# Row maxima stored from SBUF to SBUF, token numbers kept in the row buffers, expert bases added in the rank product, two powers in one GpSimd operation

### What is the reference?

```python
x = x + xattn(layernorm(x), ctx, ctx, Wq, Wk, Wv, Wo, lens)     # softmax over keys, masked by lens
f = layernorm(x).reshape(-1, 128)
expert = argmax(f @ centroids.T, axis=1)
alpha = sigmoid(sum(f * centroids[expert], axis=-1))
h = (f - mean(f)) * rsqrt(var(f) + 1e-5) * gamma[e] + beta[e]   # for the token's expert e
y = f + relu(h @ W1[e].T + b1[e]) @ W2[e].T + b2[e]
x = x + alpha * y + (1 - alpha) * f
```

### Which lines change?

- The turned maxima go from `mT` into the stack with two DMAs, one a batch, in place of one DMA into DRAM and a second, three slots (or two) later, from there. The order of the parts becomes batch, part, head.
- Token numbers stand as integers in the two row buffers from the start; GpSimd adds 1024 to them each time that a buffer is used again. VectorE's token counter and its cast go.
- The bases of the experts' regions come into the rank by one more product, of `ones16` with `base16`, whose row 0 holds them. VectorE's first pass over the rank is then the product with the one-hot, and the second pass goes.
- With v the variance, f_vare holds v + eps and v (1 + eps) + eps^2. One power of both gives (v + eps)^-0.5 and the other factor's power; the second factor is the product of (v + eps)^-0.5, v + eps and that power. GpSimd's five small operations become three.

```diff
-    NPL = 5
+    NPL = 3
...
-        m_parts = sb("m_parts", [P, 3, H, 2], BF16)
-        m_rest = sb("m_rest", [P, H, 2])
+        m_parts = sb("m_parts", [P, 2, 3, H], BF16)
+        m_rest = sb("m_rest", [P, 2, H])
...
-                pool.iota(token_f[:, :], pattern=[[S, CB]], base=0, channel_multiplier=1,
-                          allow_small_or_imprecise_dtypes=True).then_inc(s["route_init"], 1)
+                pool.iota(base16[0:1, :], pattern=[[ROOM, E]], base=0, channel_multiplier=0, allow_small_or_imprecise_dtypes=True)
+                for i in range(2):
+                    last = pool.iota(rows[i][:, :, TOKEN].bitcast(I32), pattern=[[S, CB]], base=-TOK * i, channel_multiplier=1)
+                last.then_inc(s["route_init"], 1)
...
-                steps = ((f_rstd, f_vare[:, :], neg_half[:, 0:CB], ALU.pow), (p_tmp, f_rstd[:, :], f_rstd[:, :], ALU.mult),
-                         (p_tmp, p_tmp[:, :], f_mv[:, :, 1], ALU.mult), (p_tmp, p_tmp[:, :], eps_t[:, :], ALU.add),
-                         (p_tmp, p_tmp[:, :], neg_half[:, 0:CB], ALU.pow))
+                steps = ((f_pow[:, :, :].rearrange("p a b -> p (a b)"), f_vare[:, :, :].rearrange("p a b -> p (a b)"), neg_half[:, 0:2 * CB], ALU.pow),
+                         (p_tmp[:, :], f_pow[:, 0, :], f_vare[:, 0, :], ALU.mult), (p_tmp[:, :], p_tmp[:, :], f_pow[:, 1, :], ALU.mult))
...
                 pool.wait_ge(s["feats_ready"], c + 1)
+                if not (isinstance(c, int) and c == 0):
+                    pool.sem_inc(s["pool_turn"])
+                    pool.tensor_scalar(rows[buf][:, :, TOKEN].bitcast(I32), rows[buf][:, :, TOKEN].bitcast(I32), 2 * TOK, None, ALU.add)
                 pool.tensor_tensor(rows[buf][:, :, D:2 * D], feats[:, :, :], x_all[:, bass.ds(CB * c, CB), :], ALU.add).then_inc(s["residual_ready"], 1)
...
                 act.wait_ge(s["mT_ready"], 2 * c + half + 1)
-                act.dma_start(m_scr, mT[:, :]).then_inc(s["m_written"], 16)
-
-            def max_rows(c, half, buf):
-
-                act.wait_ge(s["m_written"], 16 * (2 * c + half + 1))
-                act.dma_start(q_stack[buf][KROWS:MROWS, :, :, 2 * S * half:2 * S * (half + 1)].rearrange("p s i t -> p (s i) t"),
-                              m_scr.rearrange("(p h b) t -> p h (b t)", p=3, b=2)).then_inc(s["m_in"], 16)
+                act.sem_inc(s["act_turn"])
+                for b in range(2):
+                    act.dma_start(q_stack[buf][KROWS:MROWS, :, :, S * (2 * half + b):S * (2 * half + b + 1)].rearrange("p s i t -> p (s i) t"),
+                                  mT[48 * b:48 * (b + 1), :]).then_inc(s["m_in"], 16)
...
-                dve.tensor_scalar(f_vare[:, :], f_mv[:, :, 1], EPS, None, ALU.add).then_inc(s["route_vars"], 1)
+                dve.tensor_scalar(f_vare[:, 0, :], f_mv[:, :, 1], EPS, None, ALU.add)
+                dve.tensor_scalar(f_vare[:, 1, :], f_mv[:, :, 1], 1.0 + EPS, EPS * EPS, ALU.mult, ALU.add).then_inc(s["route_vars"], 1)
...
-                    dve.tensor_tensor(place_f[:, :, :], rank_ps.rearrange("p (b e) -> p b e", e=E),
-                                      expert_base[:, :].unsqueeze(1).broadcast_to(wide), ALU.add).then_inc(s["rank_read"], 1)
+                    dve.tensor_tensor(place_f[:, :, :], rank_ps.rearrange("p (b e) -> p b e", e=E), onehot[:, :, :], ALU.mult).then_inc(s["rank_read"], 1)
...
                 if part == 1:
-                    dve.wait_ge(s["rank_read"], c + 1)
-                    dve.tensor_tensor(place_f[:, :, :], place_f[:, :, :], onehot[:, :, :], ALU.mult).then_inc(s["place_step"], 1)
...
                     dve.reciprocal(rows[buf][:, :, GATE:GATE + 1], gate_e[:, :, :])
-                    dve.tensor_copy(rows[buf][:, :, TOKEN].bitcast(I32), token_f[:, :]).then_inc(s["row_ready"], 1)
+                    dve.wait_ge(s["rank_read"], c + 1)
...
                         dve.tensor_reduce(place[buf][:, :], place_f[:, :, :], AX.X, ALU.add).then_inc(s["place_ready"], 1)
-                    dve.wait_ge(s["row_ready"], c + 1)
-                    dve.tensor_scalar(token_f[:, :], token_f[:, :], float(TOK), None, ALU.add).then_inc(s["token_next"], 1)
-                    dve.wait_ge(s["token_next"], c + 1)
...
-                pe.transpose(mT_ps, m_parts[:, :, :, :].rearrange("q p h b -> q (p h b)"), ident16[:, :]).then_inc(s["mt_done"], 1)
+                pe.transpose(mT_ps, m_parts[:, :, :, :].rearrange("q b p h -> q (b p h)"), ident16[:, :]).then_inc(s["mt_done"], 1)
...
-                        pe.matmul(rank_ps, upto[:, :], onehot[:, :, :].rearrange("p b e -> p (b e)"), start=True, stop=False)
+                        pe.matmul(rank_ps, ones16[:, :], base16[:, :].unsqueeze(1).broadcast_to([P, CB, E]), start=True, stop=False)
+                        pe.matmul(rank_ps, upto[:, :], onehot[:, :, :].rearrange("p b e -> p (b e)"), start=False, stop=False)
```

More of the change, by code:

```diff
@@ L85, in xattn_ffn_kernel @@
         mask_scr = nc.dram_tensor("mask_scr", (B, S), BF16, kind="Internal").ap()
-        m_scr = nc.dram_tensor("m_scr", (96, S), BF16, kind="Internal").ap()
         routed = nc.dram_tensor("routed", (E * ROOM + P, PW), F32, kind="Internal").ap()
@@ L155, in xattn_ffn_kernel @@
         f_mv = sb("f_mv", [P, CB, 2])
-        f_vare = sb("f_vare", [P, CB])
-        f_rstd = sb("f_rstd", [P, CB])
+        f_vare = sb("f_vare", [P, 2, CB])
+        f_pow = sb("f_pow", [P, 2, CB])
         p_tmp = sb("p_tmp", [P, CB])
-        eps_t = sb("eps_t", [P, CB])
         feats = sb("feats", [P, CB, D])
@@ L172, in xattn_ffn_kernel @@
         place = [sb(f"place{i}", [P, CB], I32) for i in range(2)]
-        token_f = sb("token_f", [P, CB])
+        base16 = sb("base16", [P, E], BF16)
         expert_id = sb("expert_id", [P, E])
@@ L217, in xattn_ffn_kernel @@
                  "q_hi k_hi q_rest_r k_rest_r q_mid k_mid q_lo k_lo v_done v_ready scr_written "
-                 "stack_in s_done max_done m_hi m_rest1 m_mid m_rest2 mp_ready mt_done mT_ready m_written m_in "
+                 "stack_in s_done max_done m_hi m_rest1 m_mid m_rest2 mp_ready mt_done mT_ready m_in "
                  "st_done exp_done pv_done otraw_ready oq_done zinv_ready on_ready onT_done onT_ready "
-                 "wo_done x1_done out_done0 out_done1 out_done2 out_done3 stack_init0 stack_init1 ones_init v_zero v_init pool_turn sp_turn "
+                 "wo_done x1_done out_done0 out_done1 out_done2 out_done3 stack_init0 stack_init1 ones_init v_zero v_init pool_turn sp_turn act_turn "
                  "vec_in b2_in w_in0 w_in1 w_in2 w_in3 w1t_done w2t_done w1raw_ready w2T_ready beta_done w1T_ready b1_ready "
                  "route_init stat_step stats_ready route_vars pl_step feats_ready z_ready residual_ready best_ready choice_step here_ready before_ready rank_read fT_done fT_ready score_done "
-                 "gate_exp place_step place_ready onehot_ready rank_done row_ready score_read vec_turn token_next scattered vec_turned vecT_ready "
+                 "gate_exp place_step place_ready onehot_ready rank_done row_ready score_read vec_turn scattered vec_turned vecT_ready "
                  "count_done table_step pad_ready padded0 padded1 table_ready tile_in0 tile_in1 tile_in2 tile_in3 tile_in4 tile_in5 tile_in6 tile_in7 "
@@ L397, in constants @@
                 pool.memset(empty[:, :], 0.0).then_inc(s["pool_turn"], 1)
-                pool.memset(eps_t[:, :], EPS)
                 pool.memset(ones16[:, :], 1.0)
@@ L401, in constants @@
                 pool.memset(before[:, :], 0.0)
+                pool.memset(base16[:, :], 0.0)
                 for i in range(2):
@@ L427, in route_vars @@
                         pool.wait_ge(s["pl_step"], NPL * c + i)
-                    pool.tensor_tensor(out[:, :], a, b, op).then_inc(s["pl_step"], 1)
+                    pool.tensor_tensor(out, a, b, op).then_inc(s["pl_step"], 1)
                 assert NPL == len(steps)
@@ L536, in normed_out, with max_out @@
                 act.activation(oT_norm[:, :], misc[:, 0:S], ACT.Copy).then_inc(s["onT_ready"], 1)
-            def max_out(c, half):
+            def max_out(c, half, buf):
                 act.wait_ge(s["mt_done"], 2 * c + half + 1)
                 if not (isinstance(c, int) and c == 0 and half == 0):
-                    act.wait_ge(s["m_in"], 16 * (2 * c + half))
+                    act.wait_ge(s["m_in"], 32 * (2 * c + half))
                 act.activation(mT[:, :], mT_ps, ACT.Copy).then_inc(s["mT_ready"], 1)
                 act.wait_ge(s["mT_ready"], 2 * c + half + 1)
-                act.dma_start(m_scr, mT[:, :]).then_inc(s["m_written"], 16)
-            def max_rows(c, half, buf):
-                act.wait_ge(s["m_written"], 16 * (2 * c + half + 1))
-                act.dma_start(q_stack[buf][KROWS:MROWS, :, :, 2 * S * half:2 * S * (half + 1)].rearrange("p s i t -> p (s i) t"),
-                              m_scr.rearrange("(p h b) t -> p h (b t)", p=3, b=2)).then_inc(s["m_in"], 16)
+                act.sem_inc(s["act_turn"])
```

(32 more changed lines are left out.)

### What did one profiled run look like?

How to read it: one execution, slowest core, us unless ns; L and a number is a source line. 1 busy time by engine, 2 the same in 40 slices (tenths; PEclk the granted TensorE clock), 3 DMA queues, 4 the chain that set the end, 5 groups by cost and what they waited for, 6 DMA issues and landing times. The chain is left out here.

```text
span 400.6 us, 10307 instructions
## 1 busy us (share of the span) xinstructions
PE 302.8 (76%) x3079; PEld 242.6 (61%) x3079; DVE 257.8 (64%) x816; ACT 208.7 (52%) x521; POOL 157.6 (39%) x180
## 2 busy tenths in 40 slices
PE   1365697989798789698698599697403999999990
PEld 0254686667676656476466477354303999899990
DVE  6486465676888668569579579242460667668670
ACT  0561344757767457467366356363002666667660
POOL 8379110101603714614514506226570245454452
PEclk9985866999999989969989879777555899999997
DMA  5969866356545625715724600101053233333310
GB/s 115 266 214 271 240 192 145 124 152 173 166 99 187 156 67 192 192 36 204 181 90 127 169 7 7 56 4 55 1 186 98 63 100 87 98 97 95 96 46 0
DMA packets 64887, 48.62 MB, mean 121 GB/s; under 512 B 8433, under 2 KB 60062, under 8 KB 64848
## 3 DMA queue, kind: packets, MB, share of 16 engines
q1 hardware_dynamic: 56064, 38.22, 34.4%
q0 software_dynamic: 2864, 6.50, 4.6%
q10 hardware_dynamic: 5920, 3.43, 3.2%
HBM read 27.59 MB, written 21.06 MB: 121 GB/s over the span
## 5 line engine op out<-in xcount | busy, mean ns | idle before, releaser
L566 ACT ACTIVATE e_ring<-st_bank 128x512 f32<-128x512 f32 x128 | 75.5, 598 | 49.9 <-PE st_bank L1129 23.3
L909 DVE TENSOR_REDUCE neg_max<-s_bank 128x4 f32<-128x512 f32 x128 | 86.8, 685 | 17.9 <-PE s_bank L1139 17.2
L488 POOL DMA_INDIRECT out_dram<-xn,q_stack x40 | 39.4, 986 | 54.8 <-DVE xn L1018 38.5
L1139 PE MATMUL s_bank<-k_stack,q_stack 97*128 97x128 bf16 x512 | 53.0, 230 | 7.0 <-DMA k_stack<-mask_scr 5.0
L1129 PE MATMUL st_bank<-q_stack,k_stack 100*128 100x256 bf16 x256 | 52.9, 291 | 3.6 <-DVE b1T L781 1.8
L1139 PEld LDWEIGHTS s_bank<-k_stack,q_stack 97*128 97x128 bf16 x512 | 41.8, 104 | 13.8 <-DMA k_stack<-mask_scr 5.0
L1108 PE MATMUL pv_bank<-e_ring,v_blk 128*32 128x128 f32 x1024 | 44.8, 297 | 0.0
L1287 PE MATMUL pv_bank<-w_stage 128*128 128x128 f32 x320 | 43.6, 280 | 1.0 <-DVE w_stage L993 1.0
L1287 PEld LDWEIGHTS pv_bank<-w_stage 128*128 128x128 f32 x320 | 39.8, 195 | 1.8 <-DVE w_stage L993 1.6
L457 POOL TENSOR_TENSOR q_parts<-q_rest,q_parts 128x512 bf16<-128x512 f32 x8 | 9.3, 1158 | 79.3 <-ACT q_parts L577 79.3
L652 ACT ACTIVATE w_rawT<-w1T 128x512 f32 x40 | 25.2, 630 | 28.1 <-issue 26.1
(11 more groups left out here) (175 smaller groups left out, 614.4 us busy)
## 6 DMA issues: line engine op xcount, KB each, us to landing
q_stack<-q_scr SPq DMA_DIRECT2D x32, 192.0 KB
k_stack<-k_scr SPq DMA_DIRECT2D x16, 384.0 KB
q_stack<-routed SPq DMA_DIRECT2D x40, 130.0 KB, 2.0
q_scr<-q_parts SPq DMA_DIRECT2D x8, 384.0 KB, 3.4
k_scr<-k_parts SPq DMA_DIRECT2D x8, 384.0 KB, 2.3
ctx_in<-in_ctx_dram SPq DMA_DIRECT2D x8, 256.0 KB, 3.1
w_stage<-in_L_ffn_W_dram SPq DMA_DIRECT2D x8, 256.0 KB, 5.3
q_scr<-q_parts SPq DMA_DIRECT2D x8, 256.0 KB, 3.5
```

The source lines that it names most:

```text
L488: pool.indirect_dma_start(out=out_rows, out_offset=bass.IndirectOffsetOnAxis(ap=tile_in[q][:, TOKEN:TOKEN + 1].bitcast(I32), axis=0), in_= ...
L566: act.activation(e_ring[:, pos % 4], st_bank[:, pos % 2], ACT.Exp).then_inc(s["exp_done"], 1)
L909: dve.tensor_reduce(neg_max[:, (pos // 4) % 2, SG * (pos % 4):SG * (pos % 4 + 1)], s_bank[:, pos % 2], AX.X, ALU.max, negate=True).then_in ...
L1139: last = pe.matmul(s_bank[:, pos % 2, j, :], q_stack[(r + 1) % 2][0:KROWS, pr, j % 2, S * b:S * (b + 1)], k_stack[(r + 1) % 2][0:KROWS, pr ...
```

### How fast was the old version?

| | us |
|---|---|
| median of 3 runs | 403.51 (400.84 to 403.83) |
| the profiled execution, its own time | 402.37 |
| its span in the profile | 400.6 |
| granted TensorE clock, mean | 0.869 of full |
| busy: TensorE matmul | 302.8 |
| busy: VectorE | 257.8 |
| busy: ScalarE | 208.7 |
| busy: GpSimd | 157.6 |

### What was predicted before the run?

In full steps no engine alone was the limit: VectorE's row maxima free TensorE's score bank, and VectorE's work between maxima delays both. 403.5 - 0.2 (hop) - 2.3 (VectorE) + 0.1 (power, last placing) = 401.1 us, range 395.5 to 405.5.

### Faster or slower?

The edit cost 1.7% of the run time.

The change made the kernel slower: 407.28 us median (405.17 to 411.88, 10 runs) against 402.18 us (397.31 to 407.44, 10 runs) for the kernel before, measured beside it. The ratio is 1.0169, 95% interval 1.0109 to 1.0229. The forecast was 401.1 us, 395.5 to 405.5.

The account below looks back on a forecast made before the run.

Parts of the forecast that it names:

- the second hop is no limit: Row maxima: TensorE waited 0.2 us in the whole kernel for their second hop, so one hop gives about 0.2 us.
- VectorE loses the cast, a product and a step of the token numbers, worth 2.3 us: VectorE, five full steps: about 0.94 us a step less, 0.6 us after added operations, 3.0 us in all, counted as 2.3.
- Both powers in one take about 1.9 us: GpSimd, before the rows' normalisation: about 1.9 us against 1.04; hidden in full steps, +0.9 us in last chunk's drained step.
- The last placing gives 0.6 us back without its cast: VectorE's last placing: 0.6 us from the cast and 0.18 us from the product offset the drained step's +0.9 us.
- The strongest way to a slower kernel is one more long stop, with the longer power exposed, 405.9 us: One more 3.8 us TensorE stop for normalised heads, 0.9 us power exposed: 405.9 us; slower by over 1%, chance 0.15.

### Why was the prediction wrong?

The forecast was 401.1 us, 0.6% below the 403.5 us that before had then; the kernel became 1.7% slower, 407.28 us against 402.18 us. **The main cause is that ScalarE is held by the new DMA issues.** Before, ScalarE issued one DMA of 0.32 us after it had copied the maxima, and a second of 0.72 us two or three slots later. After, it issues two of 0.74 us in a row, and its next instruction comes 1.72 us after the copy in place of 0.46 us, 16 times. TensorE then waits for the exponentials: its weight loads for the second score product waited 9.2 us for them, before 0.6 us.

**The step that failed** said that the second hop is no limit, since TensorE waited for it only 0.2 us, "so one hop gives about 0.2 us". The wait was read rightly, and it was the wrong row: it prices when the rows land, not what issuing them costs the engine that issues. The kernel's list of DMAs showed the issuer; the duration of each issue (0.32 us, 0.71 us) stood in the timeline. Neither entered the sum. (The weight loads of the same product waited 0.4 us for the second hop, which changes nothing.)

The runs place it. The change with the second issue of each pair moved two or three slots later took 402.86 us; with both issues given to the sync engine, 398.34 us (4 runs); with the maxima through DRAM again, 399.15 us (5 runs). The kernel before took 403.24 us beside these three. All three keep the longer power and every part of the change that is not about the maxima, and the kernel with the sync engine makes the same pair of transfers at the same moment, so neither the power nor the transfers make the loss.

Three more measurements bear on it. The kernel before with the part on the maxima alone took 405.87 us, in the same set of runs as those three, the first set. In a second set, on another chip, the change took 411.24 us (4 runs), and the kernel with both issues on the sync engine and two DMAs added on ScalarE, whose data nobody reads, took 401.42 us; the kernel before took 405.67 us beside these two. The granted clock blurs the comparison, as it differed from run to run and, on the mean, from kernel to kernel. A straight line through the 87 runs of all kernels (a level for each kernel in each set, one slope; it gives 3.2 us less per 0.01 of mean granted clock, with 1.4 us of scatter left) puts them at a clock of 0.87, beside the median gap that their traces show between the copy of the maxima and ScalarE's next instruction:

| | gap, us | at clock 0.87, us, first set | second set |
|---|---|---|---|
| issued by the sync engine | -0.1 (overlapped) | 398.4 | |
| through DRAM again, else the change | 0.46 | 400.1 | |
| before | 0.46 | 400.7 | 402.5 |
| issues spread | 0.96 | 401.7 | |
| sync, with two dummy issues of 0.39 us | 0.99 | | 401.8 |
| one hop alone on the kernel before | 1.72 | 407.2 | |
| the change | 1.72 | | 409.3 |

The sets are to be read apart, as they are of two chips. (The first measurement of the change, in neither set, comes to 409.5 us.) In the first, a hold of 0.96 us costs 3.3 us against the sync engine, in 16 times; in the second, 0.73 us on top of 0.99 us costs 7.5 us more. This line is a fit, not an experiment. It says that the change lost 7 to 9 us; where the mean clocks were near each other, in the second set (0.867 after, 0.864 before), the change measured slower by 2.2% (ratio 1.0222, 1.0116 to 1.0329). It would also explain why one hop alone on the kernel before measured only 1.0019 (0.9966 to 1.0073) though its hold is the change's: that kernel had a mean clock of 0.873, before 0.861. Why it had is not shown; a kernel without any hold, that of the sync engine, had 0.871. So that the hold alone, without the rest of the change, makes a slower kernel rests on the fit and on its trace; that little or nothing of the loss is left without the long hold is measured.

The traces show the same order. Here is by how much the exponentials fell behind those of the kernel before (a minus: gained on them) in two stretches of each profiled execution, from the start of step 2 to that of step 4, and from there to the middle of step 8:

| | steps 2 to 4, us | steps 4 to 8, us |
|---|---|---|
| issued by the sync engine | 0.1 | -6.3 |
| through DRAM again, else the change | -0.3 | -3.5 |
| issues spread | -0.2 | -2.5 |
| sync, with two dummy issues | 1.2 | -2.6 |
| the change, two executions | 2.7, 4.3 | 1.2, 2.8 |
| one hop alone on the kernel before | 2.6 | 5.6 |

These are single executions, whose clocks differ, but the two kinds of kernel with the long hold stand apart from all others, and one hop alone, which lacks the saving on VectorE, falls furthest behind in the steps 4 to 8.

The other steps:

- *VectorE loses the cast, a product and a step of the token numbers, worth 2.3 us.* Right in kind, and sized with the wrong mean: the cast took 0.75 to 0.91 us in the five full steps and 0.14 us in the other three, so a full step was worth more than the mean of 0.59 us says. With the maxima through DRAM again and the rest kept, the exponentials gain 3.5 us in the full steps, and the change falls 1.2 to 2.8 us behind there where one hop alone falls 5.6 us behind. In the change itself VectorE is busy 3.0 us less, and in three of the full steps it waits for TensorE in the time freed: the next maximum after the placing has "0.72 <-PE s_bank" or nearly so, where before none is shown. The exact worth stays open: the rest without the hop measured 0.9825 (0.973 to 0.9919), but only 0.6 us below before at an equal clock; and beside the hold no saving shows in the total, where by the fit the change (409.3 and 409.5 us) stands 2 us above the kernel with one hop alone.
- *Both powers in one take about 1.9 us.* It took 1.67 us, against 1.04 us for one. The size stood in the trace of before: at line 378 a power of 128x8 took 1.68 us and one of 128x24 took 4.18 us. It shows in the last, drained chunk, as said, and in the one before it too: VectorE waited 1.00 and 0.15 us there before the change, 1.73 and 0.85 us after. The first line is before, the second after.

```profile
L807 DVE TENSOR_SCALAR feats<-x_all,f_mv,f_rstd 128x128 f32<-128x128 f32 x32 | 9.0, 344 | 1.2 <-POOL f_rstd L428 1.2
```

```profile
L803 DVE TENSOR_SCALAR feats<-x_all,f_mv,f_pow 128x128 f32<-128x128 f32 x32 | 8.9, 340 | 2.6 <-POOL f_pow L427 2.6
```

- *The last placing gives 0.6 us back without its cast.* It did not: there the cast had taken 0.14 us. The mean of 0.59 us came from the five full steps, in which it ran beside GpSimd's product over the rows (128x512) and ended with it.

```profile
286.76 0.14 DVE L857 CAST rows<-token_f 128x4 int32<-128x4 f32 x1
...
292.94 0.14 DVE L857 CAST rows<-token_f 128x4 int32<-128x4 f32 x1
```

- *The strongest way to a slower kernel is one more long stop, with the longer power exposed, 405.9 us.* The time came out there, but not for that reason. VectorE's waits put down to nothing in the kernel fell from 18.7 to 4.2 us and those for the first score product rose from 17.2 to 34.2 us, in all 35.9 to 38.4 us; the longest single one went from 5.2 to 4.7 us. TensorE's waits for the normalised heads, in which the extra stop was looked for, fell from 23.0 to 17.9 us, the longest from 3.8 to 3.3 us.

The Trainium skill says on the page "DMA: Bandwidth & Descriptors", section "Issuing engines are not separate DMA queues", that starting DMAs from several engines only saves the sequencer's time, "which is usually small relative to the DMA itself". The mechanism agrees with these traces: the issue took 0.74 us on ScalarE and 0.70 us on the sync engine, and moving it saved ScalarE's time alone. But here that saved time is the largest effect of all the runs, since it stood in front of an exponential or a normalisation.

### What carries over to other kernels?

A DMA that is issued from a computing engine has two prices, the landing and the issue, and only the second is paid by that engine's next instruction; read it from the queue's rows (here 0.32 us for a plain store, 0.74 us for rows scattered into three partitions). A kernel with one hop fewer in the chain can still have more issue time at one spot: here two issues in a row cost more than the same two apart, 407.28 us against 402.86 us. Where a wait's named releaser was long done, look for an issue just before the instruction that waited.

### What did the runs show of the hardware?

- The length of a DMA issue did not go by its bytes: 24 KB to DRAM took 0.32 us, 12 KB to DRAM in a three-row view 0.39 us; 12 KB from SBUF into three rows of the stack took 0.74 us, and 24 KB from DRAM into them 0.72 us.
- GpSimd's power took 1.04 us for four columns and 1.67 us for eight and 4.18 us for 24: an estimate from these is 0.41 us fixed and 0.157 us a column, on which all three lie.
- VectorE's cast of 128x4 took 0.14 us beside GpSimd's power of 128x4 and 0.75 to 0.91 us beside GpSimd's product of 128x512; each of these five casts ended within 0.04 us of that product.
- The granted TensorE clock of one kernel moved from run to run, for the kernel before from 0.849 to 0.879 on the mean of a run; the fit has 3.2 us less per 0.01 of it.
